# Self-attention units: values two units behind, own banks for the turned values, border scores added by TensorE

### What does this kernel compute?

```python
Q, K, V = [(x @ W.T).reshape(B, S, 16, 8) for W in (Wq, Wk, Wv)]
rel_idx = jnp.clip(pos[None, :] - pos[:, None], -32, 32) + 32
scores = einsum('bihd,bjhd->bhij', Q, K) / sqrt(8)
scores = scores + einsum('bihd,ijd->bhij', Q, rel_k_emb[rel_idx]) / sqrt(8)
attn = softmax(scores)
ctx = einsum('bhij,bjhd->bihd', attn, V) + einsum('bhij,ijd->bihd', attn, rel_v_emb[rel_idx])
x = layernorm(x + ctx.reshape(B, S, D) @ Wo.T + b_o)
x = layernorm(x + cross_attention(x, ctx_1024, mask))   # one head of width 128
h = silu(lin(x, w1, s1)) * lin(x, w2, s2)               # 128 -> 512
h = gelu(lin(h, h1, sh1)); h = gelu(lin(h, h2, sh2))    # 512 -> 512, twice
x = layernorm(x + lin(h, w3, s3))                       # 512 -> 128
```

### What does the change do?

The values follow two units behind the scores (LAG), with three buffers of other-half exponentials instead of two, and three flattened-query buffers instead of four. The turned values get banks of their own (TURN_BANK) in most batches. For the units below UNITS - AHEAD = 12 the border's relative scores are added by TensorE, as a product of the identity with the border tile accumulated into the bank of the other half; from unit 12 on VectorE adds them as before. A batch's maxima are turned after the next unit's first-pass products instead of before them. GpSimd's and ScalarE's extra work (masks, residuals, gate weights, biased cross values) and the first half's later stages stand at other steps, and the order of the tail differs. The pattern tile `cpat` shares space with later tiles.

```diff
@@ -80,7 +80,10 @@
 UNITS = 2 * B * G
-FLAT = 4
+FLAT = 3
+LAG = 2
+POTH = LAG + 1
 AHEAD = 20
@@ -93,6 +96,10 @@
 PE_RV = (16, 17)
+PE_BORDER = UNITS - AHEAD
+TURN_BANK = (7, 7, 2, 2, 2, 2, 0, 7)
 
@@ -141,7 +148,6 @@
         mt = sb("mt", [2 * H, 3, 2, NP, B], BF16)
-        cpat = sb("cpat", [P, S // 2])
         x2T = sb("x2T", [P, 2, TOK], F32R)
@@ -178,6 +184,7 @@
             xT_sb = sb("xT_sb", [P, B, S], stack=life)
+            cpat = sb("cpat", [P, S // 2], stack=life)
             q32 = sb("q32", [P, 2, B, P], stack=life)
@@ -197,7 +204,7 @@
             vw = sb("vw", [P, V_RUN + 32 - VC], stack=life)
-            poth = sb("poth", [P, 2, K4, P], stack=life)
+            poth = sb("poth", [P, POTH, K4, P], stack=life)
             table = sb("table", [P, T_WIDE], BF16, stack=life)
@@ -466,6 +473,10 @@
 
+            def turn_shift(n):
+                pe.wait_ge(negm_done, n + 1)
+                turn(ps[0:2 * H, 2, 0:P], negm[:, n].rearrange("p e h -> p (e h)"), ident).then_inc(negm_turned, 1)
             def natural(u):
@@ -484,26 +495,30 @@
                 if g == 0 and u >= G:
+                    turn_shift(u // G - 1)
                     pe.wait_ge(negm_copied, u // G)
...
 
-            def turn_shift(n):
-                pe.wait_ge(negm_done, n + 1)
-                turn(ps[0:2 * H, 2, 0:P], negm[:, n].rearrange("p e h -> p (e h)"), ident).then_inc(negm_turned, 1)
-
             def scores(q):
...
                 bank = bank_of("unit", q)
+                if q == 0:
+                    pe.wait_ge(rel_copied, 2 * REL_GROUPS)
                 for jh, at, done in ((1 - f, bank + 1, other_ready), (f, bank, near_ready)):
+                    adds = jh != f and q < PE_BORDER
                     for k in range(K4):
...
                         last = mm(ps[:, at, k * P:(k + 1) * P], k_st[:, b, h, jh * P:(jh + 1) * P],
-                                  queries(q, k), start=True, stop=True)
+                                  queries(q, k), start=(k == 0), stop=(k == K4 - 1 and not adds))
+                    if adds:
+                        e = EXTRA[f]
+                        there = ps[:, at, :].rearrange("p (h e i) -> p h e i", h=K4, e=2)[:, :, :, e:e + NX]
+                        last = mm(there, ident, border_tile(f, b, g), start=False, stop=True)
                     last.then_inc(done, 1)
@@ -513,22 +528,29 @@
                 if g == 0 and q >= G:
-                    pe.wait_ge(pv_kept, q // G)
+                    pe.wait_ge(pv_kept if TURN_BANK[q // G - 1] == 7 else pv_copied, q // G)
                 for side in range(2):
...
                         at = ((variant * B + b) * H + h) * VC
-                        p = R[f][:, h * B + b, :] if side == 0 else poth[:, q % 2, k, :]
+                        p = R[f][:, h * B + b, :] if side == 0 else poth[:, q % POTH, k, :]
                         last = mm(ps[32 * k:32 * k + 32, 7, g * P:(g + 1) * P], vw[:, at:at + 32], p,
...
                 pe.wait_ge(pv_copied, n + 1)
+                if n == 2:
+                    pe.wait_ge(dist_read, UNITS)
+                    pe.wait_ge(negm_copied, 2 * B)
+                elif TURN_BANK[n] == 2:
+                    pe.wait_ge(pv_kept, n)
+                elif TURN_BANK[n] == 0:
+                    pe.wait_ge(qT_copied, 1)
                 for g in range(G):
-                    last = mm(ps[:, 7, g * K4 * VC:(g + 1) * K4 * VC], pvc[:, g * P:(g + 1) * P],
+                    last = mm(ps[:, TURN_BANK[n], g * K4 * VC:(g + 1) * K4 * VC], pvc[:, g * P:(g + 1) * P],
                               con[:, SEL:SEL + K4 * VC], start=True, stop=True)
@@ -594,6 +616,8 @@
                 pe.wait_ge(qT_copied, f + 1)
+                if f == 0:
+                    pe.wait_ge(pv_kept, TURN_BANK.index(0))
                 for b in range(B):
@@ -602,7 +626,8 @@
             def turn_probabilities(f, n):
-
+                if f == 0 and n == 0:
+                    pe.wait_ge(pv_kept, TURN_BANK.index(0) + 1)
                 for b in range(2 * n, 2 * n + 2):
@@ -700,42 +725,42 @@
             for u in range(AHEAD):
-                if u % G == 0 and u >= G:
-                    turn_shift(u // G - 1)
                 natural(u)
...
                     relative(REL_FIRST + u)
-            cross_projection()
+                elif REL_FIRST + u == 2 * REL_GROUPS:
+                    cross_projection()
             for q in range(UNITS):
                 scores(q)
-                if q % G == 0 and q + AHEAD <= UNITS:
-                    turn_shift((q + AHEAD) // G - 1)
-                if q >= G and q % G == 1:
+                if q + AHEAD == UNITS:
+                    turn_shift(2 * B - 1)
+                if q == 23:
+                    attention_out(0)
+                if q == 25:
+                    turn_x(0, 0)
+                if q == 26:
+                    cross_q(0)
+                if q >= G + LAG and q % G == LAG:
                     turn_values(q // G - 1)
...
                     natural(q + AHEAD)
-                if q == 23:
-                    turn_heads(0)
-                if q == 24:
-                    attention_out(0)
-                if q == 27:
-                    turn_x(0, 0)
-                if q >= 1:
-                    values(q - 1)
+                if q >= LAG:
+                    values(q - LAG)
                 if q in PE_RV:
                     relative_values(0, PE_RV.index(q))
-                if q == 27:
-                    cross_q(0)
-                if q == 28:
+                if q == 22:
+                    turn_heads(0)
+                if q == 26:
                     cross_scores(0)
-                if q == 31:
+                if q == 30:
                     turn_probabilities(0, 0)
+            turn_probabilities(0, 1)
+            values(UNITS - 2)
+            cross_values(0)
             values(UNITS - 1)
-            turn_probabilities(0, 1)
+            cross_out(0)
             turn_values(2 * B - 1)
-            cross_values(0)
             relative_values(1, 1)
-            cross_out(0)
             relative_values(1, 0)
@@ -829,11 +854,14 @@
                 f, b, g = unit(q)
-                act.wait_ge(other_added, q + 1)
-                if q >= 2:
-                    act.wait_ge(pv_done, q - 1)
-                    act.wait_ge(border_kept, q - 1)
-                run(poth[:, q % 2].rearrange("p k i -> p (k i)"), ps[:, bank_of("unit", q) + 1, :], ACT.Exp,
+                if q < PE_BORDER:
+                    act.wait_ge(other_ready, q + 1)
+                else:
+                    act.wait_ge(other_added, q - PE_BORDER + 1)
+                if q >= POTH:
+                    act.wait_ge(pv_done, q - POTH + 1)
+                    act.wait_ge(border_kept, q - POTH + 1)
+                run(poth[:, q % POTH].rearrange("p k i -> p (k i)"), ps[:, bank_of("unit", q) + 1, :], ACT.Exp,
                     scale=float(DK) ** -0.5).then_inc(exp_other, 1)
@@ -841,6 +869,8 @@
                 act.wait_ge(pv_done, G * (n + 1))
+                if n >= 1:
+                    act.wait_ge(pv_turned, n)
                 run(pvc[:], ps[:, 7, :], ACT.Copy).then_inc(pv_copied, 1)
@@ -918,33 +948,34 @@
                     copy_shift((n + 1 - REL_FIRST) // G - 1)
+                if n == 14:
+                    copy_gate_weights()
             copy_cross_values()
...
                     copy_shift((q + AHEAD) // G - 1)
+                if q == 26:
+                    copy_q(0)
                 probabilities(q)
-                if q >= G and q % G == 0:
+                if q >= G and q % G == LAG - 1:
                     copy_values(q // G - 1)
-                if q == 13:
-                    copy_gate_weights()
                 if q in PE_RV:
...
                     copy_heads(0)
-                if q == 26:
+                if q == 25:
                     copy_x(0, 0)
-                if q == 27:
-                    copy_q(0)
+                if q == 28:
+                    cross_exp(0, 0)
                 if q == 29:
-                    cross_exp(0, 0)
+                    cross_exp(0, 1)
                 if q == 30:
-                    cross_exp(0, 1)
-            copy_probabilities(0, 0)
+                    copy_probabilities(0, 0)
+            copy_probabilities(0, 1)
+            copy_context(0)
             copy_values(2 * B - 1)
-            copy_probabilities(0, 1)
             copy_hidden_weights(0, 0)
             copy_hidden_weights(0, 1)
-            copy_context(0)
             copy_relative_values(1, 1)
@@ -1054,7 +1085,7 @@
                 gp.tensor_copy(border_tile(f, b, g),
-                               poth[:, q % 2].rearrange("p k (e i) -> p k e i", e=2)[:, :, :, k:k + NX]
+                               poth[:, q % POTH].rearrange("p k (e i) -> p k e i", e=2)[:, :, :, k:k + NX]
                                ).then_inc(border_kept, 1)
@@ -1092,8 +1123,12 @@
                 cut_shift(n)
-            for q in range(3):
```

(59 more changed lines are left out.)

### What did one profiled run look like?

The page is one execution under the profiler, slowest core; times in us unless marked ns, Lnnn a source line. Parts: engine busy times, 40 slices in busy tenths (PEclk is TensorE's granted clock), DMA queues, the critical chain, the costliest instruction groups (busy, mean ns, idle before and its releaser), DMA issues.

```text
span 255.8 us, 4788 instructions
## 1 busy us (share of the span) xinstructions
PE 203.7 (80%) x1906; PEld 150.2 (59%) x1906; DVE 163.4 (64%) x353; ACT 126.3 (49%) x197; POOL 88.5 (35%) x149
## 2 busy tenths in 40 slices
PE   1962977776979778995989599766799999789990
PEld 0442745545647656754766375544577888468790
DVE  6994888887999993439795446868344152532605
ACT  2431656563555546737557572444569324555220
POOL 7540022221764628816579302511600020000303
PEclk9995699999999996899799889799599999999999
DMA  5789678301000001013230400200000000000101
GB/s 155 218 228 229 178 199 271 100 3 31 0 5 3 0 3 26 7 25 143 49 120 0 161 8 1 82 0 3 0 0 0 0 4 0 0 0 3 41 1 41
DMA packets 13774, 14.95 MB, mean 58 GB/s; under 512 B 1592, under 2 KB 10936, under 8 KB 13368
## 3 DMA queue, kind: packets, MB, share of 16 engines
q1 hardware_dynamic: 13560, 13.86, 18.5%
q10 hardware_dynamic: 192, 0.79, 1.3%
HBM read 12.34 MB, written 2.29 MB: 57 GB/s over the span
## 4 chain that ended last, share of the span: by engine, by line
PE 42%; DVE 31%; ACT 9%; POOL 6%; DMA 5%; issue 4%; SPq 2%; POOLq 0%; DVEq 0%
PE ps L668 14%; DVE mq L1203 11%; PE ps L524 4%; PE ps L560 4%; PE ps L653 4%; DVE mr L1206 3%; PE ps L531 3%; DVE q_st L1157 3%; DMA q_st<-q_way 2%; PE ps L505 2%; DVE R L1226 2%; POOL silu L1085 2%; PE ps L621 1%; PE ps L679 1%; PE ps L465 1%
## 5 line engine op out<-in xcount | busy, mean ns | idle before, releaser
L668 PE MATMUL ps<-hid,h_upper 128*128 128x512 f32 x128 | 43.0, 418 | 3.3 <-DVE hid L1348 1.6
L1203 DVE TENSOR_REDUCE mq<-ps 128x2 f32<-128x512 f32 x64 | 41.0, 681 | 7.0 <-PE ps L481 6.9
L1065 POOL TENSOR_SCALAR rstd<-mv 128x2 f32<-128x2 f32 x12 | 3.7, 305 | 84.2 <-DVE mv L1296 84.0
L668 PEld LDWEIGHTS ps<-hid,h_upper 128*128 128x128 f32 x128 | 24.3, 197 | 11.1 <-DVE hid L1348 3.0
L836 ACT ACTIVATE poth<-ps 128x512 f32<-128x512 f32 x32 | 19.0, 592 | 22.7 <-DVE ps L1223 22.7
L481 PE MATMUL ps<-k_st,q_st 128*128 128x256 bf16 x128 | 23.9, 288 | 3.8 <-DVE mq L1203 3.7
L668 PE MATMUL ps<-hid,h_lower 128*128 128x512 f32 x64 | 25.7, 402 | 0.0
L821 ACT ACTIVATE R<-ps 128x1024 f32<-128x1024 f32 x16 | 16.3, 1025 | 17.7 <-PE ps L465 17.7
L1050 POOL COPY flat<-q_st 128x512 bf16<-128x512 bf16 x32 | 21.4, 675 | 6.3 <-DMA q_st<-m_way 6.3
L505 PE MATMUL ps<-flat,k_st 128*128 128x128 bf16 x256 | 21.5, 232 | 1.3 <-POOL flat L1050 1.3
L1226 DVE TENSOR_TENSOR R<-ps,R 128x512 f32<-128x512 f32 x32 | 21.9, 683 | 0.3
(11 more groups left out here) (146 smaller groups left out, 421.4 us busy)
## 6 DMA issues: line engine op xcount, KB each, us to landing
k_st<-k_way SPq DMA_DIRECT2D x18, 128.0 KB, 3.1
h_whole<-in_h SPq DMA_DIRECT2D x2, 1024.0 KB, 5.1
q_st<-q_way SPq DMA_DIRECT2D x12, 128.0 KB, 3.4
q_way<-q_part SPq DMA_DIRECT2D x4, 192.0 KB, 3.7
k_way<-k_part SPq DMA_DIRECT2D x4, 192.0 KB, 3.9
k_st<-k_way ACTq DMA_DIRECT2D x6, 128.0 KB, 4.7
slide<-in_relv SPq DMA_DIRECT2D x1, 768.0 KB, 4.9
xT_sb<-in_xT SPq DMA_DIRECT2D x2, 256.0 KB, 3.6
```

What stands on the lines that cost most here:

```text
L668: last = mm(ps[:, BANKS[f][o], :], h_part[layer][m][:, c:c + P], hid[f][:, layer, a, k, :], start=(k == 0 and n == 0), stop=(k == NO - 1 a ...
L1203: v.tensor_reduce(mq[:, at, h:h + 2], ps[:, n % 2, :].rearrange("p (h j) -> p h j", h=2), AX.X, ALU.max).then_inc(nat_read, 1)
```

### What were the times without the change?

| what | value |
|---|---|
| median of 3 runs | 257.64 us (256.84 to 258.1) |
| the profiled execution's own time | 257.65 us |
| its span | 255.8 us |
| TensorE busy | 203.7 us (80%) |
| VectorE busy | 163.4 us (64%) |
| ScalarE busy | 126.3 us (49%) |
| GpSimd busy | 88.5 us (35%) |
| mean granted clock of TensorE | 0.931 |
| chain that ended last, by engine | PE 42%, DVE 31%, ACT 9%, POOL 6%, DMA 5%, issue 4% |

### Faster or slower?

New time over old: 1.0128, so slower.

The changed kernel takes 260.34 us (median of 4 executions, 260.05 to 262.33), the kernel before 257.45 us beside it. The ratio is 1.0128, with a 95% interval of 1.0071 to 1.0185: 1.3% slower, where 250.3 us was forecast. The profiled execution has a span of 258.7 us (before 255.8) and a mean granted clock of 0.932.

What follows compares the result with a forecast made beforehand. VectorE was taken to set the pace in units 0 to 11, passing to TensorE; gains of 1.5 + 1.3 + 2.5 + 1.5 + 1 = 7.8 us gave 249.8 us, stated as 250.3 us for new waits, range 246.0 to 255.0 us.

Steps and rivals of the forecast that it cites:

- five gains: Whole kernel: savings of 1.5, 1.3, 2.5, 1.5 and 1 us, together 7.8 us, from 257.6 to 249.8 us.
- the rest of the kernel keeps its length: Everything outside the five counted savings: claimed to take as long as before, so no gain or cost was counted.
- The border adds: Units 0 to 11: 3.5 us of adds leave VectorE, 2.8 us of products come to TensorE; 1.5 us counted as gain.
- Ahead of the loop: Before the loop: products ahead of the maxima's turn cut VectorE's 6.9 us of waits; 1.3 us counted as gain.
- Values two behind: Units 12 to 31: lag and third buffer cover most of TensorE's 4.5 us of waits for near exponentials; 2.5 us gain.
- GpSimd's masks and residuals: On the chain between flattened queries: masks (1.09 us) and residuals (1.24 us), spread and partly moved out, give 1.5 us.
- The tail: After the loop: one pair of turned probabilities moves into the loop and the values' copy is covered; 1 us gain.
- The way to the other side: Loop start: gate weights' lower part delays it 2.6 us, TensorE loses 2.8 us, lower clock; 260 us, chance 0.07 slower.

### Why was the prediction wrong?

The forecast was 250.3 us, by a sum of five gains of 7.8 us; measured were 260.34 us, a ratio of 1.0128 (1.0071 to 1.0185). The miss has two parts. The first half's later stages, moved to earlier steps and put at nothing by the prediction, cost 2.6 to 4.7 us in the stretches where they stand, and that made the kernel slower. And the five gains did not come: with these stages put back the kernel was level with the one before, not 7.8 us faster. Stage times below are from one trace of each kernel, between the starts of ScalarE's near exponentials of the units.

**Main cause of the slowdown: the first half's heads, output projection and first norm stand too early in queues that run in order.** In the changed kernel units 20 to 24 took 12.91 us, before 9.01. With all the first half's later stages put back at their old steps, and the rest of the change kept, that stretch took 10.34 us and the kernel was level with the one before (ratio 1.0000, 0.9928 to 1.0071, on three executions; with ScalarE's copy of the values moved forward as well 1.0022, 0.9968 to 1.0076, on six, and 10.00 us). With these stages moved early in the kernel before, and nothing else but GpSimd's work that goes with them, the stretch took 12.61 us and the ratio was 1.0086 (1.0037 to 1.0136). Both directions agree. The intervals of the whole kernels touch or overlap, so that the stage times carry the argument: 12.6 to 13.4 us in the four traces with these stages early, 9.0 to 10.3 us in the three without.

Where it is lost can be read unit by unit. VectorE divides the heads (0.95 us) ahead of unit 22's adds, and unit 22 followed unit 21 after 4.11 us instead of 3.14. TensorE's output projection stands ahead of unit 24's scores, which came 2.98 us behind unit 23's instead of 1.94; VectorE then makes both moments of the norm in one piece (2.3 us) ahead of unit 24's add, where the kernel before had that add first and the next unit's between the two; unit 24 followed unit 23 after 3.90 us instead of 1.00. That TensorE turns the heads ahead of unit 23's scores shows no loss there (2.66 us instead of 2.63). None of these orders was undone by itself. GpSimd's earlier masks and residuals are not the cause, as they stayed in the kernel with the stages put back. With the cross-attention's steps alone put back the ratio was 1.0049 (0.9994 to 1.0104), and the stretch still took 12.75 us.

**The step that failed: "the rest of the kernel keeps its length".** The prediction priced the masks, the residuals and the values of the loop's second part, and never the steps of the heads, the projection and the norm, which the diff moves by one or two. It put them at nothing, and they were the largest cost of all: putting them back gave 2.6 us in units 20 to 24 and 3.3 us in units 20 to 31, and moving them early in the kernel before cost 3.6 and 4.7 us. The other 1.3 us of the 3.9 us in units 20 to 24 stayed with the stages put back.

**The border adds, 1.5 us.** The prediction let TensorE's added products cut a relief of 3.5 us on VectorE down to 1.5 us. Units 0 to 12 became 1.49 us shorter (30.77 to 29.28), which looks like a hit. It is not one: with the adds put back on VectorE the stretch took 29.40 us. The difference of 0.12 us is less than the spread of kernels with the products (29.16 to 29.77 us); the shortening belongs to other parts of the change, and which of them (the values two behind, the later turn of the shift) was not run alone. TensorE did reach 9.2 of 10 us as forecast, but VectorE stayed at 9.35 and not 8.5: the term was mis-sized, as with both engines nearly full next to nothing was left of the relief.

**Ahead of the loop, 1.3 us.** The first flattened queries came at 62.18 us instead of 63.32, so 1.14 us were there. TensorE, which had stood 2.80 us for them (1.34 us before), started the scores at 62.87 us instead of 64.01, and then the lead was lost. TensorE's timelines, before and then after:

```profile
64.01 0.62 PE L505 MATMUL ps<-flat,k_st 128*128 128x128 bf16 x8 [1.34 <-POOL flat L1050]
64.46 0.27 PE L495 MATMUL ps<-con,negm 128*32 128x128 f32 x1
```

```profile
62.87 0.51 PE L516 MATMUL ps<-flat,k_st 128*128 128x128 bf16 x4 [2.80 <-POOL flat L1081]
...
64.99 0.42 PE L478 MATMUL ps<-con,negm 128*32 128x128 f32 x1
```

After, the border product and the next unit's products stand ahead of the turned shift, for which ScalarE waits in order before the first exponential, and the granted clock was 0.50 from 64 to 66 us, where it had been 1.00. The near exponential of unit 0 started at 66.10 us, 0.66 later than before. Kernels with the same work up to there started it between 64.71 and 67.03 us, so this 0.66 us alone is within their spread; two of these six traces were earlier than before, by 0.27 and 0.73 us, and none by the 1.3 us.

**Values two behind, 2.5 us.** The mechanism was right and the size was not: the values' waits for the near exponentials went from 4.5 us to 0, but the waits for the copy of a batch's values before it is turned went from 2.3 us to 6.0 us. And the second half's queries are flattened only when the last shift, made from the first pass's last maxima, has been placed, at 102.68 us against 103.29. Values two behind don't hasten that. TensorE now comes there early and stands. Its timeline after:

```profile
103.37 0.62 PE L516 MATMUL ps<-flat,k_st 128*128 128x128 bf16 x8 [2.84 <-POOL flat L1081]
...
104.76 3.21 PE L582 MATMUL ps<-R,slide 128*32 128x256 f32 x32
```

The relative values behind that wait took 3.21 us at a low clock, 1.93 us in the kernel before. Units 12 to 20 took 1.07 us more. What the stop costs hangs on the clock behind it: in the kernel with only the cross-attention's steps put back, whose work is the same up to unit 20, TensorE stood 2.56 us there, the granted clock then was 1.00 and units 12 to 20 took 21.53 us, 0.9 us less than before. Both stretches, the changed kernel first:

```profile
105.00:108.00 3.00, 3.00 (x35) 1.33 (x27) 0.00 (x0) 0.38 (x1) 0.69 (x2) 0.60 0.00 0
```

```profile
105.00:108.00 3.00, 3.00 (x72) 1.95 (x62) 1.06 (x3) 2.01 (x3) 1.52 (x3) 1.00 0.00 0
```

The Trainium skill, "TensorE: Matmul & The Clock Gate", section "HAM oscillation — how this bites in real kernels", describes a kernel in which waits for transfers put TensorE back to the low clock, so that each next stretch starts cold. The trace of the changed kernel agrees, with 0.60 granted from 105 to 108 us behind its stop of 2.84 us; the other one, with 1.00 behind 2.56 us, does not show it.

**GpSimd's masks and residuals, 1.5 us.** They did leave the chain, and units 24 to 31 took 19.09 us instead of 19.27. That is 0.2 us, and 0.9 us (18.39 us) with the first half's stages put back. TensorE stood 2.52 us for the copy of the values at 144 us, where it had stood 2.90 us for an exponential held up by the masks. One wait replaced the other; how much the masks and the residuals give by themselves was not run.

**The tail, 1 us.** From the last near exponential to the gate's first product it took 16.13 us instead of 15.63, and 15.33 to 15.52 us in four variants of the changed kernel, so 0.1 to 0.3 us of the 1 us came at most. In the trace the kept values and the reciprocal of the sums (0.30 and 0.55 us) now stand on VectorE between the last relative values and their transposition, ahead of the gate's input; their part was not run alone.

**The way to the other side.** The prediction's was the gate weights' lower part delaying the loop by 2.6 us, with a lower clock, to 260 us. The number came close and the mechanism was another: that work ran from 50.54 to 53.06 us, and the last shift was cut at 54.61 us, 1.2 us earlier than before.

### What carries over to other kernels?

In queues that run in order, moving a stage one step earlier moves its waits ahead of work that was ready; before doing so, compare when its input is ready with what would then stand behind it, and place it behind the next unit's scores and adds. A gain ahead of an arrival that it doesn't hasten (here the second half's shift at about 103 us) can be lost in the wait for it, and more than lost where TensorE then comes back at 1.2 GHz: units 12 to 20 took 23.49 us so, and 21.53 us where it came back at 2.4 GHz. And a stretch that became shorter by the amount that was forecast doesn't show the reason: undoing the part is what told 0.12 us from 1.5.

### What did the runs show that was not expected?

A single stop of TensorE of 2.6 to 3.1 us doesn't always have the same price. Six kernels with a stop of 2.8 to 3.1 us ahead of unit 0 started its near exponential between 64.71 and 67.03 us. Stretches of two of them, first the changed kernel with the first half's later stages put back and ScalarE's copy of the values moved forward, then with these stages put back alone:

```profile
64.00:66.00 2.00, 1.64 (x22) 1.27 (x22) 2.00 (x5) 1.78 (x4) 2.00 (x2) 1.00 0.00 0
```

```profile
64.00:66.00 2.00, 2.00 (x14) 1.61 (x12) 0.62 (x2) 0.00 (x0) 2.00 (x3) 0.50 0.00 0
```

The one kept the clock at 1.00 after a stop of 2.98 us, the other had 0.50 after 3.08 us, with the same instructions up to there. From the first scores (62.58 and 63.71 us) to unit 0's near exponential it was 2.13 us at the one clock and 3.32 us at the other, 1.2 us apart. The 25 executions of the kernel before that were taken beside four of the runs spread over 254.8 to 262.7 us, which is more than the whole effect, so that a single trace shows where time lies and not how much of it is the change's.
